# A fused state-space and channel mixer: the opening reordered, z of the first tile in two halves, and the tail split 384 and 128

**Trace summary.** One profiled execution on the slowest core, in us unless ns is written; L12 is line 12 of the kernel. 1 busy time (PEld: TensorE's weight loads), 2 busy tenths in 40 slices (PEclk: granted clock), 3 DMA queues, 4 the chain that ended last, 5 costly groups with the idle time before them and its releaser, 6 DMA issues.

```text
span 877.2 us, 12299 instructions
## 1 busy us (share of the span) xinstructions
PE 865.6 (99%) x3751; PEld 697.6 (80%) x3751; DVE 785.1 (90%) x1419; ACT 537.4 (61%) x869; POOL 309.3 (35%) x479
## 2 busy tenths in 40 slices
PE   9999999999999999999999999999999999999997
PEld 6777878888888888888888888888888888887885
DVE  7999998989989899998999989899898989979675
ACT  5586565747656576564756647586465756647562
POOL 4652415225251333414235242343414335131214
PEclk9999999999999999999999999999999999999999
DMA  9014344233343324344233343334344233431002
GB/s 343 7 47 97 48 97 97 72 87 64 71 90 87 87 65 96 48 96 96 59 89 68 74 93 75 90 75 96 48 91 89 67 87 48 97 49 48 1 1 96
DMA packets 254999, 68.74 MB, mean 78 GB/s; under 512 B 237440, under 2 KB 237440, under 8 KB 254464
## 3 DMA queue, kind: packets, MB, share of 16 engines
q1 hardware_dynamic: 254976, 68.46, 34.1%
HBM read 22.29 MB, written 16.78 MB: 45 GB/s over the span
## 4 chain that ended last, share of the span: by engine, by line
PE 85%; DVE 6%; POOL 3%; SPq 2%; DVEq 1%; issue 1%; ACT 1%; DMA 1%; POOLq 0%
PE av L288 13%; PE av L290 13%; PE av L289 13%; PE kr L288 13%; PE kr L289 13%; PE kr L290 13%; PE bb L289 1%; PE bb L288 1%; PE zb L288 1%; PE bb L290 1%; PE zb L289 1%; PE zb L290 1%; SPq L195 1%; DVEq L881 1%; SPq L219 1%
## 5 line engine op out<-in xcount | busy, mean ns | idle before, releaser
L1384 POOL TENSOR_TENSOR smalls<-smalls 128x2 f32<-128x2 f32 (+2 forms) x118 | 46.7, 396 | 426.9 <-DVE smalls L882 425.9
L880 DVE BATCH_NORM_STATS2 smalls<-x 128x6 f32<-128x512 f32 x192 | 129.2, 673 | 3.8 <-DMA x<-in_x_dram 2.6
L1439 POOL TENSOR_TENSOR x<-x,sig 128x512 f32<-128x512 f32 x60 | 83.5, 1404 | 105.4 <-ACT sig L558 105.3
L1386 POOL TENSOR_TENSOR smalls<-smalls 128x2 f32<-128x2 f32 (+2 forms) x118 | 108.2, 917 | 9.2
L558 ACT ACTIVATE sig<-sig,smalls 128x512 f32<-128x512 f32 x60 | 47.1, 806 | 100.6 <-POOL smalls L1395 100.6
L288 PE MATMUL kr<-mix_hi,wk_hi 128*128 128x512 f32 x256 | 101.1, 395 | 1.5 <-DVE mix_lo L986 1.5
L288 PE MATMUL av<-wv_hi,ka_hi 128*128 128x512 f32 (+1 forms) x260 | 102.0, 392 | 0.0
L289 PE MATMUL av<-wv_lo,ka_hi 128*128 128x512 f32 (+1 forms) x260 | 101.8, 392 | 0.0
L290 PE MATMUL av<-wv_hi,ka_lo 128*128 128x512 f32 (+1 forms) x260 | 101.8, 392 | 0.0
L288 PE MATMUL av<-wd_hi,xT_hi 128*128 128x512 f32 x256 | 101.2, 395 | 0.0
L289 PE MATMUL av<-wd_lo,xT_hi 128*128 128x512 f32 x256 | 101.1, 395 | 0.0
(11 more groups left out here) (138 smaller groups left out, 1930.6 us busy)
## 6 DMA issues: line engine op xcount, KB each, us to landing
x<-in_x_dram SPq DMA_DIRECT2D x15, 1024.0 KB, 5.1
out_dram<-x SPq DMA_DIRECT2D x15, 1024.0 KB, 4.3
xTs<-xn SPq DMA_DIRECT2D x224, 64.0 KB, 2.3
x1T<-x1n SPq DMA_DIRECT2D x224, 64.0 KB, 2.3
x<-in_x_dram SPq DMA_DIRECT2D x4, 256.0 KB, 3.2
x<-in_w_d_dram SPq DMA_DIRECT2D x1, 1024.0 KB, 7.5
xTs<-in_w_v_dram SPq DMA_DIRECT2D x1, 1024.0 KB, 11.9
x<-in_w_k_dram SPq DMA_DIRECT2D x1, 1024.0 KB, 13.8
```

The source lines that it names most:

```text
L880: v.bn_stats(stats[:, kind, tb % 2, :], in_ap).then_inc(bn[kind], 1)
L1384: g.tensor_tensor(vare[:, kind, s], mv[:, kind, s, 1], epsilon[:, 0:blocks], ALU.add).then_inc(ve[kind], 1)
L1386: g.tensor_tensor(rstd[:, kind, s], vare[:, kind, s], mhalf[:, 0:blocks], ALU.pow).then_inc(rs[kind], 1)
L1439: g.tensor_tensor(x1[:, par, tb, :], x1[:, par, tb, :], sig[:, tb, :], ALU.add).then_inc(y_done, 1)
```

**Timings so far.**

| what | value |
|---|---|
| profiled execution | 878.96 us, span 877.2 us |
| TensorE busy | 865.6 us, 99% of the span, granted clock 0.999 |
| VectorE / ScalarE / GpSimd busy | 90% / 61% / 35% |
| z of tile 0 on TensorE | first of 12 matmuls at 12.57 us; b follows at 15.39 us |
| six blank matmuls ahead of z | 10.66 us, 1.64 us |
| last V block, 24 matmuls of 256 columns | first starts at 867.81 us, last at 870.43 us |
| last three multiplications of VectorE, 2 x 256 columns and joined statistics | 870.16 to 872.24 us |

**Reference program.**

```python
# x is (2, 4096, 512); all in float32
def attn(x):                       # x is already layer-normalised
    delta = softplus(x @ Wdelta + bdelta)              # 128 states ("z")
    A_bar_log = delta * -softplus(A)
    B_bar = delta * (x @ Wb + bb)                      # ("b")
    L = clip(cumsum(A_bar_log, axis=1), -20, 20)
    L_shift = concat([0, L[:, :-1]])
    h = exp(L) * cumsum(B_bar * exp(-L_shift), axis=1)
    return h @ Wc + bc + x @ Wd + bd
def ffn(x):                        # x is already layer-normalised
    x_prev = concat([0, x[:, :-1]])
    xr, xk = mu_r*x + (1-mu_r)*x_prev, mu_k*x + (1-mu_k)*x_prev
    r = sigmoid(xr @ W_r)
    return r * (square(relu(xk @ W_k)) @ W_v)
x = x + layernorm(attn(layernorm(x)))
x = x + layernorm(ffn(layernorm(x)))
```

**Change tried.** The z product of tile 0 is done for 256 tokens at a time, each half after the low parts of its two blocks; three of the blank matmuls now stand between z and b. xn of block 2 goes from ScalarE to VectorE, and GpSimd leaves out the two steps that only ScalarE needed for blocks 1, 2 and 3. The last V block is cut at column 384. The epsilon of the last layer norm's last tile is added by VectorE. The written order of the calls of all four engines changes in `first` and `last`; the loop body does not.

```diff
+        ON_DVE = (1, 2, 3)
+        LAST_COLS = (slice(0, 3 * DM // 4), slice(3 * DM // 4, DM))
...
+        def scales_left_out(n):
+
+            return len(ON_DVE) if not isinstance(n, int) else sum(tb < n for tb in ON_DVE)
...
+            def proj_z_half(k):
+                if k == 0:
+                    pe.wait_ge(s_wlo[0], 1)
+                pe.wait_ge(xlo_done, 2 * k + 2)
+                ks = slice(2 * k * P, (2 * k + 2) * P)
+                mm = three(z_bank[:, ks], [(wdelta_hi[:, c, :], wdelta_lo[:, c, :], xT_hi[:, c, ks], xT_lo[:, c, ks])
+                                           for c in range(CH)])
+                if k == 1:
+                    mm.then_inc(z_ready, 1)
+
             def proj_b(t):
                 if isinstance(t, int) and t == 0:
+                    pe.wait_ge(xlo_done, 4)
...
-                if isinstance(t, int) and t == 0 and tb >= 2:
+                if isinstance(t, int) and t == 0:
...
-                    for half_bank, k in ((av_bank[tb], slice(0, DM // 2)), (av_bank[0], slice(DM // 2, DM))):
+                    for half_bank, k in ((av_bank[tb], LAST_COLS[0]), (av_bank[0], LAST_COLS[1])):
...
                 t1(0, 0)
                 keep_clock(1)
                 t1(0, 1)
+                t1(0, 2)
                 keep_clock(2)
-                t1(0, 2)
                 t1(0, 3)
                 keep_clock(3)
+                proj_z_half(0)
+                proj_z_half(1)
                 keep_clock(4)
-                proj_z(0)
                 proj_b(0)
+                att_x(0, 2)
+                att_x(0, 1)
                 att_x(0, 0)
                 t1(1, 0)
-                att_x(0, 2)
-                att_x(0, 1)
                 t1(1, 1)
                 att_h(0, 0)
                 att_h(0, 1)
@@ -433,15 +451,15 @@
                 t1(1, 3)
                 att_h(0, 3)
                 proj_z(1)
+                proj_b(1)
                 att_x(1, 2)
-                att_x(1, 3)
                 t2(0, 0)
                 t2(0, 1)
-                att_x(1, 0)
+                att_x(1, 1)
                 t2(0, 2)
                 t2(0, 3)
-                proj_b(1)
-                att_x(1, 1)
+                att_x(1, 3)
+                att_x(1, 0)
                 k_product(0, 0)
...
                 load_exp_log()
+                a_softplus()
                 xn_block(0, 0, 0)
-                a_softplus()
+                xT_hi_block(0, 0)
                 weight_hi(0, 0)
-                xT_hi_block(0, 0)
-                xn_block(0, 0, 2)
+                weight_hi(1, 0)
                 xT_hi_block(0, 1)
                 xT_hi_block(0, 2)
                 xT_hi_block(0, 3)
                 weight_hi(2, 0)
...
                 scale_prev(0, 0, 2)
+                mix_round(0, 0, 0)
                 scale_prev(0, 0, 3)
-                mix_round(0, 0, 0)
                 mix_round(0, 0, 1)
-                xn_block(2, 0, 0)
+                weight_hi(7, 3)
                 mix_round(0, 0, 2)
+                scale_prev(0, 1, 0)
                 mix_round(0, 0, 3)
-                scale_prev(0, 1, 0)
-                xn_block(2, 0, 1)
                 decay(1)
                 scale_prev(0, 1, 1)
+                scale_prev(0, 1, 2)
+                xn_block(2, 0, 0)
+                xn_block(2, 0, 1)
+                k_relu(0, 0)
+                k_hi(0, 0)
                 xn_block(2, 0, 2)
-                k_relu(0, 0)
+                k_square(0, 0)
                 xn_block(2, 0, 3)
-                k_hi(0, 0)
-                k_square(0, 0)
-                weight_hi(7, 3)
-                scale_prev(0, 1, 2)
+                weight_hi(8, 3)
                 k_relu(0, 1)
...
             def gate_half(k):
                 dve.wait_ge(v_ready, 4 * NT + k)
-                ks = slice(k * DM // 2, (k + 1) * DM // 2)
+                ks = LAST_COLS[k]
                 out = gated(NT - 1, TB - 1)[:, ks]
                 v.tensor_tensor(out, av_bank[0 if k else TB - 1][:, ks], out, ALU.mult).then_inc(w_done, 1)
 
             def gate_half_stats(k):
                 dve.wait_ge(w_done, 4 * NT + k)
-                v.bn_stats(stats[:, 3, k, :], gated(NT - 1, TB - 1)[:, k * DM // 2:(k + 1) * DM // 2]).then_inc(bn[3], 1)
+                dve.wait_ge(mvd[3], 4 * NT - 1)
+                v.bn_stats(stats[:, 3, k, :], gated(NT - 1, TB - 1)[:, LAST_COLS[k]]).then_inc(bn[3], 1)
...
+            def variance_last(tb):
+                dve.wait_ge(mvd[3], 4 * NT - 3 + tb)
+                v.tensor_scalar(vare[:, 3, tb:tb + 1], mv[:, 3, tb, 1:2], EPS, None, ALU.add).then_inc(ve[3], 1)
...
                 ln1_first(1)
+                a_clamp()
                 ln1_first(2)
-                a_clamp()
                 ln1_first(3)
                 xn_first_block(1)
-                weight_lo(0, 0)
-                a_negative()
+                xn_first_block(2)
                 xT_lo_block(0, 0)
                 xn_first_block(3)
+                a_negative()
+                weight_lo(0, 0)
+                mix_col0(0, 0, 0)
                 xT_lo_block(0, 1)
-                mix_col0(0, 0, 0)
                 xT_lo_block(0, 2)
                 xT_lo_block(0, 3)
...
                 ln1_stats(2, 0, 1, 0)
                 ln1_stats(2, 0, 1, 1)
                 ln1_stats(2, 0, 1, 2)
+                decay_steps(1)
+                mix(0, 0, 0)
                 ln1_stats(2, 0, 1, 3)
-                mix(0, 0, 0)
                 mix(0, 0, 1)
                 mix(0, 0, 2)
...
                 gate_stats(u, 0)
                 centre_last(0)
+                variance_last(0)
                 gate(u, 1)
+                gate_stats(u, 1)
                 y_add_last(0)
-                gate_stats(u, 1)
+                variance_last(1)
                 centre_last(1)
                 gate(u, 2)
                 y_add_last(1)
                 gate_stats(u, 2)
                 gate_half(0)
                 centre_last(2)
+                gate_half_stats(0)
                 gate_half(1)
-                gate_half_stats(0)
+                variance_last(2)
                 gate_half_stats(1)
                 gate_halves_joined()
+                variance_last(3)
+                centre_last(3)
                 y_add_last(2)
-                centre_last(3)
                 y_add_last(3)
...
-                    scales(0, tb, 1, tb + 1, tb)
+                    if tb in ON_DVE:
+                        inverse_std(0, slice(tb, tb + 1), tb + 1, tb)
+                    else:
+                        scales(0, tb, 1, tb + 1, tb)
...
             def last_scales(tb):
-                inverse_std(3, slice(tb, tb + 1), 4 * NT - 3 + tb, 2 * NT - 2 + tb)
+                pool.wait_ge(ve[3], 2 * NT - 1 + tb)
+                g.tensor_tensor(rstd[:, 3, tb:tb + 1], vare[:, 3, tb:tb + 1], mhalf[:, 0:1], ALU.pow).then_inc(rs[3], 1)
...
                 weight_lo(6, 1)
+                weight_lo(8, 1)
+                weight_lo(6, 2)
+                att_scale(0, 0)
+                weight_lo(8, 2)
+                att_scale(0, 1)
                 weight_lo(7, 0)
+                x1n_scales(0, 0)
                 weight_lo(7, 1)
-                weight_lo(8, 1)
-                att_scale(0, 0)
-                att_scale(0, 1)
-                weight_lo(8, 2)
-                x1n_scales(0, 0)
-                weight_lo(6, 2)
                 x1n_scales(0, 1)
+                weight_lo(7, 2)
                 weight_lo(6, 3)
-                weight_lo(7, 2)
+                scales(0, 0, TB, 12, 6)
                 weight_lo(8, 3)
-                scales(0, 0, TB, 12, 6)
                 weight_lo(7, 3)
```

More of the change, by code:

```diff
@@ L455, in first @@
                 r_product(0, 2)
+                r_product(0, 3)
                 v_product(0, 0)
[L457 removed]
                 v_product(0, 1)
@@ L490, in last @@
                 att_x(NT - 1, 0)
+                proj_b(NT - 1)
                 att_x(NT - 1, 1)
-                proj_b(NT - 1)
+                att_x(NT - 1, 2)
                 k_product(NT - 2, 0)
                 k_product(NT - 2, 1)
+                att_h(NT - 1, 0)
+                att_h(NT - 1, 1)
                 k_product(NT - 2, 2)
                 k_product(NT - 2, 3)
-                att_h(NT - 1, 0)
-                att_h(NT - 1, 1)
-                att_x(NT - 1, 2)
                 att_h(NT - 1, 2)
                 att_x(NT - 1, 3)
+                att_h(NT - 1, 3)
                 r_product(NT - 2, 0)
-                att_h(NT - 1, 3)
                 r_product(NT - 2, 1)
                 r_product(NT - 2, 2)
+                r_product(NT - 2, 3)
                 t2(NT - 1, 0)
-                r_product(NT - 2, 3)
                 t2(NT - 1, 1)
@@ L655, in first @@
                 softplus_exp_log(0)
+                weight_hi(3, 0)
+                xn_block(1, 1, 0)
                 weight_hi(8, 0)
[L657 to L660, removed]
                 weight_hi(6, 0)
                 decay(0)
```

(159 more changed lines are left out.)

56 lines of the change are left out of this document (27 added, 29 removed).

**Outcome.** Run time stayed within half a per cent, down by 0.38%.

The changed kernel takes 876.25 us (median of 6 runs, 875.49 to 876.51) against 879.48 us before (median of 6, 879.11 to 879.98). The ratio is 0.9962 with a 95% interval of 0.9951 to 0.9972, so 3.2 us, 0.4%, less. The profiled execution took 876.41 us with a span of 874.5 us, 2.6 us less than the span before (877.17 and 874.53 us). The profiled execution of before (878.96 us) was quicker than the six timed ones and that of after a little slower than their median, so the traces explain 2.6 of the 3.2 us.

The account below looks back on a forecast made before the run. The prediction took the time as TensorE's almost unchanged work plus the opening's holes and the tail. Gains of 0.6 (early z), 1.2 (mix) and 0.3 (tail) made 2.1 us, so 877.3 us, range 876.0 to 879.0.

Parts of the forecast that it names:

- About 1.2 us back at the mix.: Opening, near 55 us: xn of tile 2 behind all four roundings recovers about 1.2 of the k product's 1.5 us mix_lo wait.
- The early z is worth 1.3 us, 0.7 go to the blanks, 0.6 are left if the later links move.: Opening: z of tile 0 ends near 14.1 instead of 15.39 us; three blanks cost 0.7, leaving 0.6 us.
- TensorE never stands between the loop's start and the last product.: Loop's first product to last matrix product: TensorE has no waits; all in its list, including long ones, are in the opening.
- The tail gives 0.2 to 0.4 us, counted as 0.3, and the split almost nothing.: Tail: epsilon on VectorE takes about 0.2 instead of 0.71 us, gaining 0.2 to 0.4; the 384/128 split adds almost nothing.
- The fear that a full VectorE would turn the earlier z into a longer wait for mix_lo: Opening: the earlier z only lengthens the mix_lo wait; with three blanks and the tail's variance steps, 880.0 us.

**Why the prediction was right, and where a step failed.**

The prediction said 877.3 us, faster, with 876.0 to 879.0 as its range; the measured time is 876.25 us. The direction and the main mechanism were right. The gains were added up to 2.1 us, where the medians show 3.2 and the traces 2.6. The 0.5 us between the sum and the traces come from a whole place that was left out (0.74 us), less 0.1 and 0.2 us by which the opening and the tail were counted too high. The other 0.6 us lie between traces and medians, and no step of the prediction bears on them.

The main cause is one call in ScalarE's order. In the kernel before, the first xn of tile 2 stood between the second and the third rounding of the first mix. It waited 1.96 us for GpSimd's scales, and the third chunk of the first k product started 1.34 us late behind it. With that call, and the one after it, moved behind the roundings and nothing else changed, the kernel took 877.95 us against 879.52 (ratio 0.9983, interval 0.9973 to 0.9992), and the first z of the loop started 1.34 us earlier, at 91.69 instead of 93.03 us. That is half of the 2.6 us by which the span shrank. With the first of the two calls put back in the changed kernel, it took 879.83 instead of 876.25 us, 3.6 more. About 1.7 of these are a granted clock that fell to half behind the wait. In three of the ten runs the mean clock stayed at 0.998, and there the call cost 1.9 us.

Step by step:

- "About 1.2 us back at the mix." Right: 1.34 us by itself. In the changed kernel the list of waits shows only 1.5 us falling to 1.1 us, since TensorE reaches the mix sooner and waits at the first chunk. VectorE is late there: x of tile 2 kept it standing for 1.75 us, and the two decay steps are ahead of the first mix. The lead of 0.96 us at z of tile 1 shrinks to 0.46 at the first k product and then grows to 1.61.
- "The early z is worth 1.3 us, 0.7 go to the blanks, 0.6 are left if the later links move." The second low part was put at 11.35 us and came at 11.33, the fourth near 12.4 and came at 12.53. The z product ended about 1.0 us earlier, not 1.3: it starts at 11.48 us and takes 2.90 us in halves, against 2.82 in one piece, so that the blanks start at 14.38. They cost 0.70 us and b is 0.31 us earlier. With z in one piece again the loop's first z came at 91.80 us instead of 91.32. So the halves are worth 0.48 us in the traces (0.9 between the medians, 877.13 and 876.25), close to the 0.6 forecast, but by another way: the chain to h_lo starts earlier, and the wait for it, which the prediction left standing, is gone. At z of tile 1 they were still worth 0.81 us (34.67 us against 35.48 with z in one piece); the wait for the mix cut that to 0.48.
- "TensorE never stands between the loop's start and the last product." This is the step that failed. Its list had two waits for mix_lo, together 1.5 us and the longest 1.2, and the second one was taken to be in the opening with the first. It stands at 794.63 us, in the last stage, and there are shorter holes beside it that are hidden under the length of the pipelined matmuls. With the last stage's new order and tail alone the kernel took 878.31 us against 879.44 (ratio 0.9987, interval 0.9977 to 0.9996), and the way from the last stage's z to the last V block fell from 86.25 to 85.51 us: 0.74 us for which the sum had no term. Behind the new opening it was a little less, 0.57 us (86.08 to 85.51).
- "The tail gives 0.2 to 0.4 us, counted as 0.3, and the split almost nothing." Too much: 0.12 us between the two traces (9.35 to 9.23 us from the last V block to the end), and 0.12 with the old opening as well. The epsilon step did its part: it took 0.15 us on VectorE against 0.71 on GpSimd, and GpSimd's last step started 0.26 us after the joined statistics instead of 0.87, 0.61 less. Two things took most of that back. The joined statistics were ready 4.63 us after the last V block began, before 4.43: the 12 matmuls of 128 columns started 0.11 us apart, no closer than those of 256, so the last matmul came 3.28 us after the first instead of 2.62, and the epsilon steps stand on VectorE in the same stretch. And the last add started 0.35 us after its scale, since VectorE was still at the block before (870.90 to 871.25 us), instead of 0.13 (873.79 to 873.92). No run had the split without the epsilon step, so that the share of each is not shown.
- The fear that a full VectorE would turn the earlier z into a longer wait for mix_lo was right for 0.33 of the halves' 0.81 us, and not for more.

The parts come out even: 1.34 for the moved call (measured in the old kernel) and 0.48 for the halves (measured in the new one) are 1.8 us, against 1.71 for the whole opening. Since the two were taken in different surroundings that is no proof, but little is left over for the opening's other moved calls to explain. The other moves of the opening, such as xn of block 2 on VectorE, had no run of their own. With the 1.71 us of the opening, 0.07 for the loop, 0.74 for the last stage and 0.12 for the tail come to the 2.64 us of the spans.

**What to carry to other kernels.**

Where an engine runs a written order, look at the calls that wait longest for another engine and at what stands behind them: one call that isn't needed yet, ahead of one that TensorE needs now, cost 1.34 us, and in the tighter schedule about 2 us, with 1.7 more in the runs whose clock fell behind it. Before you say that a bottleneck engine stands only here or there, find each wait of its list in the timeline, and compare starts of matmuls rather than their idle brackets. A gap that a DMA leaves on VectorE can be less than it looks: here two steps put into it ran beside GpSimd's passes and took 3.26 us instead of 1.15. And before you cut a product's last piece smaller, look whether its matmuls get any quicker.

**What the runs showed of the hardware.**

**VectorE beside GpSimd.** A 128x513 tensor_scalar step took 0.46 us while GpSimd was idle, and 1.59 us when it started with a GpSimd pass over 128x512 elements (1.32 us long). A tensor_tensor with two inputs in SBUF took 0.69 us with GpSimd idle and 1.67 us when it started 0.37 us into the next pass (1.49 us long). They ended 0.28 and 0.55 us after the pass beside them, so most of each step came when the pass was over. The Trainium skill, SBUF — State Buffer, section "Who interferes with whom", has VectorE and GpSimd share a pair of ports, which a VectorE step with two SBUF inputs or in a 2-port mode needs. The Trainium skill calls that an exclusive lock there, and says of the second to come that it "fully blocks". The trace agrees nearly: with the rest of the pass (1.31 and 1.12 us) in full the steps would have taken 1.77 and 1.81 us, and they took 0.18 and 0.14 less.

**TensorE's clock after a short wait.** With the xn call put back, TensorE was busy 0.31 us between 56 and 58 us, and had waited 0.56 and 0.23 us shortly ahead. From 59.09 to 62.59 us its matmuls then started 0.43 us apart, and the granted clock of 60 to 62 us was 0.50, that is 1.2 GHz instead of 2.4 GHz. This cost about 1.7 us on top of the 2.1 us by which the waits had made the fourth chunk late. It didn't happen each time: of ten runs seven had a mean clock of 0.996 and a median of 879.87 us, three 0.998 and 878.16 us. In the kernel before, TensorE was busy 0.82 us in the same stretch, with one wait of 1.18 us, and the clock stayed at 1.00. The Trainium skill, TensorE: Matmul & The Clock Gate, section "Part 1: The HAM clock gate", gives the gate that follows TensorE's own activity just these two levels. The trace agrees: the granted clock is 1.00 from 56 to 59 us, 0.50 from 59.3 to 62.5 and 1.00 again from 62.7, so that the 0.80 and 0.85 of the stretches beside are means over both levels.

**Matmuls of few columns.** The 24 of z with 256 columns started 0.12 us apart, those of the old last V block 0.11, against 0.23 for 512 columns: halving the width cost next to nothing here. Those of the new last V block started 0.17 us apart with 384 columns and 0.11 with 128. So in this kernel, which loads weights for each matmul (3763 of either), 128 columns went no faster than 256.

**A small GpSimd step beside VectorE.** In the kernel before, the epsilon step of the last layer norm (128x1) took 0.19 us on GpSimd for the first three blocks of the last tile, each time beside a VectorE step with at most one tensor input in SBUF. The fourth took 0.71 us. It started at 872.32 us, 0.09 after a VectorE add over 128x512 elements with two inputs in SBUF (872.23 to 872.98), and ended 0.05 after it. So the 0.71 us, on which the tail's term was built, are the price of that place and not of the step; it is a single case.
